# Attention and routed experts on one core: dispatch sends spread over blocks, a longer output ring, weight loads on another queue, bias split and last attention output moved

### What is the reference?

```python
x = L0_attn_x                                    # (8, 256, 128) float32
def attn(x):                                     # 16 heads of depth 8
    q, k, v = split(x @ w_qkv + b_qkv)
    q, k = _rope(q), _rope(k)
    attn = softmax(einsum('bhtd,bhsd->bhts', q, k) / sqrt(8))
    return merge(einsum('bhts,bhsd->bhtd', attn, v)) @ w_fc + b_fc
def ffn(x):                                      # 8 experts, hidden 512
    logits = einsum('btd,de->bte', x, Wg) + bg
    top2_vals, top2_idx = jax.lax.top_k(logits, 2)
    scores = softmax(top2_vals)
    combine = einsum('btk,btke->bte', scores, one_hot(top2_idx, 8))
    h = gelu(einsum('btd,edh->bteh', x, W1) + b1)
    y = einsum('bteh,ehd->bted', h, W2) + b2
    out = einsum('bted,bte->btd', y, combine)
    return layer_norm(x + out, gamma, beta)
x = layernorm(x + attn(x))
x = ffn(x)
```

### What does the change do?

The W1 and W2 loads (four, 1 MB each) are issued by SyncE instead of ScalarE: the first behind the first two diagonal copies, the others behind the diagonal copy of each of the next three steps. The ten blanking fills follow as 1, 1, 2, 3, 3 a step instead of two a step. The output ring has eight rows instead of four, in a tensor of its own. Chunk 3 is sent one tile (two sends) a block, ahead of the deliveries of blocks 7 to 10, instead of all ahead of block 8; the deviation, the gap exponential and the additions of beta go to other blocks. The split of the expert biases moves from the head of the last step to its end. The last batch's output (`oT0`, `oT1`, `attT`, `fc`) is done before the first block's rows are turned; what follows in TAIL starts a block or more earlier. FIFTH, SIXTH and LAST are reordered in a few places.

```diff
-X_RING, S_RING, G_RING, Y_RING = 6, 3, 4, 4
+X_RING, S_RING, G_RING, Y_RING = 6, 3, 4, 8
...
-        y_sb = wst[:, 1, 0:Y_RING * D].rearrange("p (n d) -> p n d", d=D)
+        y_sb = sb("y_sb", [P, Y_RING, D])
...
-        LAST = [["rank2", "m12", "oT0"], ["m13", "cnt0"], ["m14", "oT1"], ["m15"], ["attT", "pref0"], [], [], ["shB", "pv0", "fc"], [], ["pv1"], [], [], [], [], [], ["pv2", "pv3"]]
-        LAST_VECTOR = ["m12", "rank2", "oT0", "m13", "m14", "oT1", "cnt0", "m15", "nB", "shB", "pref0", "fc"]
-
-        TAIL = [["oT0", "oT1"], ["attT"], ["fc"], ["x3"], ["gate3"], ["rank3", "cnt1"], ["pref1"]]
+        LAST = [["rank2", "m12"], ["m13", "oT0", "cnt0"], ["m14", "oT1"], ["m15"], ["attT", "pref0"], [], [], ["shB", "pv0",
+                "fc"], [], ["pv1"], [], [], [], [], [], ["pv2", "pv3"]]
+        LAST_VECTOR = ["m12", "rank2", "oT0", "cnt0", "m13", "m14", "oT1", "m15", "nB", "shB", "pref0", "fc", "bias"]
+
+        TAIL_FIRST = ["oT0", "oT1", "attT", "fc"]
+        TAIL = [["n3"], ["x3"], ["gate3"], ["rank3", "cnt1"], ["pref1"]]
...
+        FILLS_AFTER = (1, 1, 2, 3, 3, 0)
...
+            def load_weights(k):
+
+                if k < 2:
+                    sp.dma_start(wst[:, k, :].rearrange("p (e h) -> p e h", e=4), w1[4 * k:4 * (k + 1)].rearrange("e d h -> d e h")).then_inc(in_w[k], 16)
+                else:
+                    sp.dma_start(w2_f[:, 4 * (k - 2):4 * (k - 1)],
+                                 w2[4 * (k - 2):4 * (k - 1)].rearrange("e (m p) d -> p e m d", p=P)).then_inc(in_w[k], 16)
+
+            load_weights(0)
             sp.wait_ge(empty, 1)
+            filled = 0
             for s in range(NB - 2):
                 diagonal(s + 2, s % 2)
-                for fill in FILLS[2 * s:2 * s + 2]:
+                if s < 3:
+                    load_weights(s + 1)
+                for fill in FILLS[filled:filled + FILLS_AFTER[s]]:
                     blank_units(*fill)
+                filled += FILLS_AFTER[s]
...
             for b in range(BLOCKS):
-                if b == 2:
+                if b == 0:
                     deviation(3)
-                if b == 8:
-                    send(3)
+                if 7 <= b < 7 + CT:
+                    send(3, [b - 7])
+                if b == 12:
                     gap_exponential(1, slice(UNITS[0], NT), NC)
-                if b in (12, 14, 16, 18):
-                    with_beta((b - 12) // 2)
+                if b in (13, 15, 17, 19):
+                    with_beta((b - 13) // 2)
...
-            load_weights(0)
-            load_weights(1)
             step(0, 0)
-            load_weights(2)
-            load_weights(3)
...
             def step(s, par):
-                if s == NB - 1:
-                    output_biases()
...
+                    if what == "bias":
+                        output_biases()
+                        continue
...
+            for what in TAIL_FIRST:
+                tail(what)
             turn_in(0)
             turn_in(1)
...
-                for what in TAIL[b] if b < len(TAIL) else []:
+                for what in TAIL[b] if 0 < b < len(TAIL) else []:
                     tail(what)
```

More of the change, by code:

```diff
@@ L251, in block_program @@
                        "k0", "m6", "m7", "k1", "m8", "m9", "q0", "m10", "shA", "m11", "q1"]
-        FIFTH = [["m12", "v0"], ["m13", "oT0", "oT1"], ["m14", "v1"], ["m15"], ["m0"], ["attT", "m1", "shB"], ["m2", "pv0"], ["m3", "fc"], ["x0", "m4"], ["m5", "k0"], ["k1", "m6", "gate0"], ["m7", "pv1", "q0"], ["m8"], ["m9", "shA"], ["m10", "rank0", "pv2"], ["m11", "q1", "pv3"]]
-        FIFTH_VECTOR = ["n0", "m12", "m13", "oT0", "oT1", "m14", "m15", "m0", "shB", "m1", "m2", "m3", "fc", "m4", "m5", "k0", "m6", "k1", "gate0", "m7", "nA", "m8", "q0", "m9", "shA", "rank0", "m10", "m11", "q1"]
@@ L256, in block_program @@
-        SIXTH = [["m12", "v0"], ["m13", "oT0"], ["m14", "oT1"], ["v1", "m15"], ["m0"], ["attT", "m1", "x1"], ["m2", "pv0", "shB"], ["m3", "fc"], ["gate1", "m4"], ["m5"], ["m6"], ["m7", "rank1"], ["m8"], ["pv1", "m9", "shA"], ["m10", "x2", "pv2"], ["m11", "gate2", "pv3"]]
-        SIXTH_VECTOR = ["n1", "m12", "m13", "oT0", "oT1", "m14", "m15", "nB", "m0", "m1", "m2", "shB", "m3", "fc", "m4", "m5", "gate1", "m6", "m7", "nA", "rank1", "m8", "n2", "m9", "m10", "shA", "m11", "gate2"]
-        LAST = [["rank2", "m12", "oT0"], ["m13", "cnt0"], ["m14", "oT1"], ["m15"], ["attT", "pref0"], [], [], ["shB", "pv0", "fc"], [], ["pv1"], [], [], [], [], [], ["pv2", "pv3"]]
@@ L260, in block_program @@
-        LAST_VECTOR = ["m12", "rank2", "oT0", "m13", "m14", "oT1", "cnt0", "m15", "nB", "shB", "pref0", "fc"]
-        TAIL = [["oT0", "oT1"], ["attT"], ["fc"], ["x3"], ["gate3"], ["rank3", "cnt1"], ["pref1"]]
+        FIFTH = [["m12", "v0"], ["m13", "oT0", "oT1"], ["m14", "v1"], ["m15"], ["m0"], ["attT", "m1", "shB"], ["pv0", "m2"],
+                 ["m3", "fc"], ["x0", "m4"], ["m5", "k0"], ["k1", "m6", "gate0"], ["m7", "pv1", "q0"], ["m8"], ["m9", "shA"],
+                 ["pv2", "rank0", "m10"], ["m11", "q1", "pv3"]]
@@ new lines, in block_program @@
+        FIFTH_VECTOR = ["n0", "m12", "m13", "oT0", "m14", "m15", "oT1", "m0", "shB", "m1", "m2", "m3", "fc", "m4", "m5", "k0",
+                        "m6", "k1", "gate0", "m7", "nA", "q0", "m8", "m9", "shA", "rank0", "m10", "m11", "q1"]
+        SIXTH = [["m12", "v0"], ["m13", "oT0"], ["m14", "oT1"], ["v1", "m15"], ["m0"], ["attT", "m1", "x1"], ["m2", "pv0",
+                 "shB"], ["m3", "fc"], ["gate1", "m4"], ["m5"], ["pv1", "m6"], ["m7", "rank1"], ["m8"], ["m9", "shA"], ["m10",
+                 "x2", "pv2"], ["m11", "gate2", "pv3"]]
@@ new lines, in block_program @@
+        SIXTH_VECTOR = ["n1", "m12", "m13", "oT0", "m14", "oT1", "m15", "nB", "m0", "m1", "m2", "shB", "m3", "fc", "m4", "m5",
+                        "gate1", "m6", "m7", "nA", "rank1", "m8", "n2", "m9", "m10", "shA", "m11", "gate2"]
+        LAST = [["rank2", "m12"], ["m13", "oT0", "cnt0"], ["m14", "oT1"], ["m15"], ["attT", "pref0"], [], [], ["shB", "pv0",
+                "fc"], [], ["pv1"], [], [], [], [], [], ["pv2", "pv3"]]
+        LAST_VECTOR = ["m12", "rank2", "oT0", "cnt0", "m13", "m14", "oT1", "m15", "nB", "shB", "pref0", "fc", "bias"]
@@ L299, in tail_bank @@
         def tail_bank(what):
-            return [use for unit in TAIL for use in unit].index(what) % 2
+            return (TAIL_FIRST + [use for unit in TAIL[1:] for use in unit]).index(what) % 2
         def last_held(s, what):
@@ L509, in shift_halves, with send @@
                 nc.gpsimd.tensor_tensor(cols[:, :, :, at + 1], whole, cols[:, :, :, at], ALU.subtract).then_inc(nm_ready, 1)
-            def send(c):
+            def send(c, tiles):
                 k = span_of_chunk(c)
@@ L516, in send @@
                 pool.wait_ge(x1_done, CT * (c + 1))
-                for n in range(CT * c, CT * (c + 1)):
+                for n in [CT * c + t for t in tiles]:
                     for choice in range(2):
@@ L565, in _ @@
             pool.wait_ge(ids_done, 1)
-            send(0)
+            send(0, range(CT))
             deviation(2)
-            send(1)
-            send(2)
+            send(1, range(CT))
+            send(2, range(CT))
             gap_exponential(0, slice(0, UNITS[0]), 3)
@@ L608, in _ @@
         def _(act):
[L609 to L616, removed]
             act.wait_ge(in_xT[0], 16)
@@ L733, in gelu @@
                 nc.scalar.activation(g_f[:, b % G_RING, :], pS[:, b % 2, :], ACT.Gelu).then_inc(gelu_done, 1)
+            turned(NB - 1, pR[:, tail_bank("attT"), :])
             turned_high(0)
@@ L743, in _ @@
                 for what in TAIL[b] if b < len(TAIL) else []:
-                    if what == "attT":
-                        turned(NB - 1, pR[:, tail_bank("attT"), :])
                     if what == "x3":
@@ L1067, in tail @@
             def tail(what):
+                if what == "n3":
+                    normalise(NC - 1)
+                    return
                 bank = pR[:, tail_bank(what), :]
@@ L1072, in tail @@
                     residual(NB - 1, bank)
-                    normalise(NC - 1)
                 elif what == "gate3":
@@ L1090, in _ @@
                     tail(what)
-                if b == 20:
+                if b == 21:
                     weights(0)
```

### Where does the old version spend its time?

How to read it: one execution, slowest core, us unless ns; L and a number is a source line. 1 busy time by engine, 2 the same in 40 slices (tenths; PEclk the granted TensorE clock), 3 DMA queues, 4 the chain that set the end, 5 groups by cost and what they waited for, 6 DMA issues and landing times.

```text
span 334.8 us, 8072 instructions
## 1 busy us (share of the span) xinstructions
PE 268.3 (80%) x2538; PEld 192.5 (58%) x2538; DVE 214.9 (64%) x700; ACT 163.4 (49%) x359; POOL 149.2 (45%) x213
## 2 busy tenths in 40 slices
PE   6819994999999999879788868899499999997000
PEld 2702553656566565635444448789399989896000
DVE  4829883888889889789869524652354222998270
ACT  4600763666676766547434744344245445464212
POOL 9380220222222310107357813347886444678831
PEclk9965996999999999999985979999699999999655
DMA  7690019619090936902001121123112224601121
GB/s 205 168 299 9 0 27 246 206 32 193 17 198 13 178 54 143 153 2 73 26 32 42 57 67 42 35 62 90 50 56 81 65 66 118 202 26 58 55 94 31
DMA packets 38371, 29.88 MB, mean 89 GB/s; under 512 B 2998, under 2 KB 33718, under 8 KB 38332
## 3 DMA queue, kind: packets, MB, share of 16 engines
q1 hardware_dynamic: 33724, 20.03, 27.2%
q0 software_dynamic: 2496, 5.15, 4.6%
q10 hardware_dynamic: 2112, 4.19, 3.8%
HBM read 12.42 MB, written 14.85 MB: 81 GB/s over the span
## 4 chain that ended last, share of the span: by engine, by line
PE 54%; DVE 17%; issue 8%; POOL 7%; DMA 6%; ACT 3%; SPq 2%; ACTq 2%; POOLq 0%; DVEq 0%
PE pO L1417 10%; PE pO L1219 7%; DVE nm L791 6%; PE pR L1187 6%; PE pS L1206 6%; POOL xg L519 3%; PE pS L1395 3%; PE pS L1400 3%; PE pS L1402 3%; PE pS L1401 3%; DMA kD<-kT 2%; PE pS L1161 2%; PE pS L1167 2%; PE pS L1162 2%; PE pS L1163 2%
## 5 line engine op out<-in xcount | busy, mean ns | idle before, releaser
L678 ACT ACTIVATE e_ring<-pS 128x512 f32<-128x512 f32 x128 | 74.3, 599 | 71.2 <-PE pS L1206 61.8
L791 DVE TENSOR_REDUCE nm<-pR 128x2 f32<-128x512 f32 x128 | 84.1, 686 | 21.8 <-PE pR L1187 21.4
L529 POOL DMA_INDIRECT yg<-wst,y_to x46 | 46.3, 1006 | 45.0 <-DVE y_to L1018 30.4
L1187 PE MATMUL pR<-kD,qT 128*128 128x512 bf16 x128 | 53.1, 419 | 10.8 <-DMA kD<-kT 7.8
L1206 PE MATMUL pS<-qT,kD 128*128 128x256 bf16 x256 | 51.1, 285 | 6.3 <-ACT e_ring L678 6.1
L1417 PE MATMUL pO<-w_f,e_ring 128*128 x368 | 52.6, 287 | 0.9 <-ACT e_ring L733 0.9
L1012 DVE TENSOR_TENSOR xs_lo<-pS,xs_hi 128x128 bf16<-128x128 f32 x46 | 13.2, 287 | 54.7 <-ACT xs_hi L717 54.4
L1417 PEld LDWEIGHTS pO<-w_f,e_ring 128*128 128x128 f32 x368 | 45.5, 194 | 1.8 <-issue 1.1
L519 POOL DMA_INDIRECT xg<-x1w,posu x32 | 32.4, 1013 | 31.3 <-issue 25.2
L507 POOL CAST nm_cols<-nm 128x16 bf16<-128x16 f32 x12 | 3.0, 253 | 84.9 <-DVE nm L791 79.8
L733 ACT ACTIVATE e_ring<-pS 128x512 f32<-128x512 f32 x46 | 27.4, 597 | 26.1 <-PE pS L1402 25.6
(11 more groups left out here) (221 smaller groups left out, 514.9 us busy)
## 6 DMA issues: line engine op xcount, KB each, us to landing
xg<-blank SPq DMA_DIRECT2D x7, 780.0 KB, 9.3
x_row<-xg SPq DMA_DIRECT2D x46, 65.0 KB, 1.9
kD<-kT SPq DMA_DIRECT2D x32, 64.0 KB, 2.1
wst<-w ACTq DMA_DIRECT2D x2, 1024.0 KB, 8.5
kD<-yg SPq DMA_DIRECT2D x3, 512.0 KB, 5.2
xg<-blank SPq DMA_DIRECT2D x1, 1105.0 KB, 13.0
xg<-blank SPq DMA_DIRECT2D x1, 1040.0 KB, 8.9
xT_f<-xT SPq DMA_DIRECT2D x4, 256.0 KB, 11.3
```

The lines of the kernel that those rows point to most:

```text
L529: nc.gpsimd.indirect_dma_start(out=yg[k], out_offset=bass.IndirectOffsetOnAxis(ap=y_to[:, b:b + 1], axis=0), in_=y_sb[:, b % Y_RING, :], i ...
L678: nc.scalar.activation(e_ring[:, h // 2 % 4, h % 2].rearrange("p c t -> p (c t)"), pS[:, h % 2, :], ACT.Exp, scale=SCALE).then_inc(exp_don ...
L791: V.tensor_reduce(nm[:, tc, h:h + 2], pR[:, u % 2, :].rearrange("p (h t) -> p h t", t=T), AX_X, ALU.max, negate=True).then_inc(max_done, 1)
L1187: mm(pR[:, u % 2, :], qT[:, par, g, tc * P:(tc + 1) * P], kD[:, par, g, 2 * pair:2 * pair + 2, :], start=True, stop=True).then_inc(max_sco ...
```

### How fast was the old version?

| what | value |
|---|---|
| median of 3 runs | 336.66 us (336.65 to 338.11) |
| the profiled execution, its own time | 337.03 us |
| its span | 334.8 us |
| PE busy | 268.3 us, 80% |
| DVE busy | 214.9 us, 64% |
| ACT busy | 163.4 us, 49% |
| POOL busy | 149.2 us, 45% |
| granted TensorE clock, mean | 0.906 of full speed |

### What was predicted before the run?

Bound: heads in order on TensorE, VectorE and ScalarE through attention, then TensorE at some 2.0 us a block, GpSimd for the last ten. Five gains, about 18 us, less 1 us for new waits, gave 319.5 us, range 313 to 327.

### Faster or slower?

The edit saved 5.0% of the run time.

The changed kernel takes 320.0 us, the median of 4 runs (319.78 to 320.21), against 336.65 us (336.3 to 338.11) of the kernel before on the same chip. The ratio is 0.950, with a 95% interval of 0.947 to 0.953. The profiled execution took 320.21 us; its span is 318.0 us, against 334.8.

A forecast was written before the change was run, and what follows sets the result against it.

The forecast's parts named there:

- W2 loads off ScalarE: After the first batch: ScalarE's 3.93 us issue delays the next exponential 4.07 us; about 5 us go, plus 2 of slow matmuls.
- First diagonal copy freed of the two W1 loads that moved beside it: At the first score maxima, which wait for a 6.83 us copy while both W1 loads move: 2 us from issuing them later.
- Bias split moved to the end of the last step: On VectorE, 0.67 + 1.28 us in the chain ahead of a maximum and the last positions: 2 us from moving it behind.
- Last batch's output ahead of the first block: From 197 to 224 us: output work fills the wait for first rows, may outlast it 1 to 2 us; net 2 to 3.
- Eight output rows and spread sends: At chunk 3's eight sends: two a block put GpSimd back less than 8 us, covered by eight rows; 5 to 6 us.
- GpSimd's last stretch only shifts: In the last ten blocks, set by GpSimd: earlier sends don't shorten this stretch, which only shifts.
- The way to a slower kernel: Weight loads queued with diagonal copies: three later copies each hold a batch up 6.83 us, giving 339 us; chance of slower 0.03.
- new waits: Taken off the sum of the gains for waits that the change might add: 1 us.

### Why was the prediction right, and which of its steps were not?

The forecast was 319.5 us, 313 to 327, from a sum of five gains; 320.0 us was measured against 336.65. The main cause of the gain is the issue of the weight loads: with the loads alone moved to SyncE, and the blanking fills regrouped for it, the span fell from 334.8 to 325.1 us, 9.7 of the 16.8 us of the whole change. (The two spans are of different chips. On the later one the kernel before took 333.81 to 343.2 us and this one 326.79 to 332.33, 7.0 us apart at their lowest and 11.5 at the medians.) The longer output ring and the spread sends bring the next 6.0 us.

- **W2 loads off ScalarE, forecast 7 us (5 of pause, 2 of slow matmuls behind it): right.** The stretch between the ends of the first two batches shrank by 6.3 us, 24.5 to 18.3. With the loads left on ScalarE but one step apart it shrank by 5.8 us, to 18.7, the two issues taking 0.85 and 0.75 us; back to back the second had taken 3.93 us. So the harm was the second issue right behind the first, and SyncE is not needed for most of the cure. Whether the load ahead or the traffic still under way held that issue was not separated.
- **First diagonal copy freed of the two W1 loads that moved beside it, forecast 2 us: right in kind, too small.** The copy took 3.27 us instead of 6.83 with the weight loads alone moved, and TensorE's wait for it fell from 7.8 to 4.5 us; with both W1 loads left on ScalarE the wait was 7.6 us. Which of the two loads mattered was not separated. The lead at the end of the first batch is 3.0 us in the changed kernel.
- **Bias split moved to the end of the last step, forecast 2 us: this step failed.** Its 0.67 + 1.28 us were read as a plain subtraction, as they stood in the chain. With the split put back at the head, all else changed, the kernel took 320.49 us on another chip, 0.5 us more, and its span was 0.2 us longer (318.2 against 318.0). The end of attention moved by 0.9 us, not 2. At its new place the split runs beside the last of the 24 sends, which then takes 1.73 us instead of 0.97 and lands after 4.8 us, where the median send lands after 2.4; the first rows are fetched 1.9 us later. That late fetch costs nothing by itself: the first hidden product comes 2.3 us behind the last batch's residual on VectorE with the split at either place. It comes 1.4 us earlier than with the split at the head, but at a granted clock of 0.66 instead of 0.83 in the 4 us from 192 us on, and 0.24 us are left at the first delivery. That the clock is what takes the rest was not tested. Nor was the move tested in the kernel before, where the first block hung on the sends. The Trainium skill, "SBUF — State Buffer", section "SBUF: two separate sides", says that some VectorE instructions lock GpSimd out of a port pair and keep it from writing the descriptors of its own DMAs. That section names the two-port modes of VectorE for this, and it has an instruction with two SBUF inputs, as the long half of the split is, take the port pair only against a GpSimd instruction that reads SBUF. So the send of 1.73 us beside the split, in both the kernel before and the changed one, fits the page in kind only. With the output work put back among the blocks the send that began 0.25 us ahead of the split took 1.06 us; no run here shows the port itself.
- **Last batch's output ahead of the first block, forecast 2 to 3 us net after an overrun of 1 to 2: about right in the net, both terms too small.** With that work put back among the blocks the kernel took 322.19 us, 2.2 us more, on another chip. The overrun is 2.6 us (first hidden product at 186.3 against 188.9), the saving among the first seven blocks 4.6 us (19.0 against 14.4 us for six deliveries; the forecast had 4). Some 1.4 us of that saving are slow matmuls behind the wait for the last deviation, and the kernel with only the weight loads moved, which has the same chain and a granted 1.00 there, did not have them (17.6 us).
- **Eight output rows and spread sends, forecast 5 to 6 us: right, by 6.0 us**, but the picture behind it, one stall by a full ring, was too simple. They come between the 7th and the 31st delivery, 50.8 us instead of 56.8. The ring alone brought 3.0 us of that stretch (335.12 us in all), and with it nothing waited for the ring any more; TensorE stopped later, when VectorE asked at block 20 for the additions of beta that GpSimd, late with its deliveries, had not done. The spreading alone brought 3.4 us (334.5 us in all), with ScalarE still held by the full ring for 4.5 us.
- **GpSimd's last stretch only shifts: right**, 36.9 us for the last 15 deliveries before and 36.6 after. **The way to a slower kernel, weight loads that hold up the diagonal copies of SyncE's queue, did not come**: from the second batch to the fifth both kernels need 54.8 us (73.68 to 128.50, and 64.44 to 119.26).

That the total is so near 319.5 is in part luck. The five terms add up to 18 to 20 us, of which the low end was taken, less 1 us for new waits. Against them the first copy brought 1 us more, the bias split at least 1.5 us less and the W2 loads 0.7 us less. One piece is not explained: some 1 us of the lead at the end of attention arises in the seventh step, which takes 22.5 to 22.6 us in all five kernels with the weight loads apart or moved, and 23.5 to 24.6 us in the three others. Two of the five have the old orders FIFTH, SIXTH and LAST, so it is not the reordering, which was not tested by itself.

### What carries over to other kernels?

In this kernel an engine that also computes could issue one 1 MB load between its own instructions at little cost, but not two in a row: look at the duration of the second issue, not the first, and put them a stage apart or on an idle queue. A longer ring let the producer run through a burst of its consumer, but the consumer was then late for everything else that it does; look for the next thing that somebody wants from it, and spread the burst as well. An instruction's duration on the chain is no measure of what moving it brings: here 1.95 us on the chain brought 0.2 to 0.5 us, and only putting it back alone showed that.

### What did the runs show of the hardware?

- Issuing a 1 MB load of 512-byte pieces held ScalarE's queue for 0.85 us by itself and for 3.93 us directly behind another one.
- An indirect send issued by GpSimd takes 0.97 us. In six of the eight traces one begins 0.39 us behind the start of the 1.28 us instruction of the bias split (34x1024, two inputs in SBUF) on VectorE, and takes 1.73 us each time. In the kernel with the output work put back the send began 0.25 us ahead of that instruction and took 1.06 us.
- The first diagonal copy took 6.83 us in the chain with two 1 MB loads issued just ahead of it (at 15.86 and 16.36 us), and 3.27 us with both loads issued later (the first at 19.92 us).
- On the two later chips every kernel with four output rows scattered from run to run, by 4.3 and 3.8 us (before, on either chip), 4.5, 4.4 and 3.4 us (loads moved, second W2 load later, spread sends), runs over 1.5% above the kernel's fastest left out, and every one with eight rows less, by 0.3 us (ring alone), 1.2 and 0.9 us (the changed kernel with output work or bias split put back). On the first chip it was 1.8 us against 0.4. That a stall on landed deliveries passes the scatter of DMA times on, and a ring without stall does not, would fit, but it was not tested.
- In the changed kernel TensorE was granted 0.50, the lower of its two levels (1.2 GHz), from 189 to 194 us, behind a stretch of 7 us in which it was busy 2.92. It took 2.02 us for the eight matmuls of the first W2 product and 1.11 us in the next block: filling a gap with small dependent pieces did not keep the clock up here.
